# ScalarE's newest tap ahead of its copies, GpSimd's norms ahead of its head work, and a third projection bank in place of a third copy bank

## The chip, the cores and the metric

The program runs on one core of a Trainium2 chip. The engines are TensorE (PE), VectorE (DVE), ScalarE (ACT) and GpSimd (POOL), with SyncE (SP) issuing the DMAs; each runs its own instructions in order and waits on semaphores for the others. The metric is the device time of one launch in microseconds.

## The reference

The input is 16 sequences of 256 tokens by 256 channels, all in f32. Two sandwich layers follow each other: a selective state-space block (SSD) with 32 heads, a state of 64 and a chunk of 128, and a feed-forward layer with two experts, of which each token uses one.

```python
def _L0_attn_ref(u, W_in, z_bias, conv_w, conv_b, D, rms_w, W_out):
    proj = jnp.einsum('bld,ed->ble', u, W_in)
    xBC, z, A_log = jnp.split(proj, [CONV_DIM, CONV_DIM + D_INNER], axis=-1)
    z = z + z_bias
    A_log = -jax.nn.softplus(A_log)
    xp = jnp.pad(xBC, ((0, 0), (D_CONV - 1, 0), (0, 0)))
    conv = conv_b + sum((xp[:, w:w + L, :] * conv_w[:, w] for w in range(D_CONV)))
    xBC = jax.nn.silu(conv)
    x, Bm, Cm = jnp.split(xBC, [D_INNER, D_INNER + NHEADS * D_STATE], axis=-1)
    Y = _ssd(X, A_log, Bm, Cm, CHUNK)
    Y = Y + D[None, None, :, None] * X
    yg = y * jax.nn.silu(z)
    yn = yg * jax.lax.rsqrt(jnp.mean(yg * yg, axis=-1, keepdims=True) + 1e-05) * rms_w
    return jnp.einsum('ble,de->bld', yn, W_out)

x = x + _layernorm(_L0_attn_ref(_layernorm(x, axis=-1), ...), axis=-1)
x = x + _layernorm(_L0_ffn_ref(_layernorm(x, axis=-1), ...), axis=-1)
```

In `_ssd` a head's part within a chunk is `exp(segsum(A))` (a lower triangle of decays) times the scores C B, times X; a state carries one chunk into the next. The convolution has four taps, so a channel's projection is multiplied and shifted four times, and silu follows.

## The kernel before

The 16 sequences go as 8 pairs; a pair is a pass of 512 tokens. Eight passes of the SSD block run one behind another, software-pipelined: a pass's heads are mixed while the next tiles are projected, and the last part of a pass (its second half of outputs, the gate, the output projection, the norm) runs within the next pass. Behind the passes come eight passes of the experts.

A pass has 34 tiles of 128 channels (`TILES`): two of x and 32 of B and C, walked in 32 slots `n`; slots 0 and 1 take an x tile too. All engines' programs are written out by hand, slot by slot, in `one_pass` of each engine, and the order of the code is the order of the queue. The work of one tile:

- TensorE, `project` (line 928; its matmuls are recorded at L913): six matmuls 128x512, the product of high and low parts, into one of two `p_proj` banks. It waits on `s_tap0` until VectorE has read the tile two back for the last time.
- ScalarE, `newest_tap` (L1208): reads the bank, multiplies by tap 3, adds the bias and writes the tile into `bc` (or `xT`).
- VectorE, `taps` (L1619): three times multiply-add from the bank, shifted by 1, 2 and 3 tokens. The order in a slot is: takes of copies, the last tap of the tile before, the tap shifted by 1 (which waits for ScalarE's newest tap), `mix` of a head (L1625), the tap shifted by 2.

Eight tiles make an octet. At `n % 8` = 1 and 2 ScalarE applies silu to pairs of tiles of the octet before (L1217; `silu_x` L1222 and `silu_z` L1230 once a pass). Between functions of different tables ScalarE loads one: a record of 1.28 us.

Heads run behind the octets. GpSimd makes a head's exponents (`decay_exponents`: a subtract, L1386, then the causal mask by `affine_select`, L1390, which waits for its own subtract), ScalarE takes Exp (`decays`, L1244), TensorE computes scores for two heads (`scores`, L990, when VectorE's `mix` has freed `p_g`), VectorE multiplies both (`mix`), and at `n % 4` = 0 TensorE applies four heads to x (`mix_quad`, L1006), which frees their decay buffers. There are eight of these, so GpSimd's subtract of a head waits for the `mix_quad` of the head eight before.

All other products of TensorE go through jobs: transposes of B (`BT`, L1027), states (`ST`, `SX`), outputs from states (`YO`, L1064), transposes of y (`YH`, `YT`), the projections of z and a (`ZA`), the output projection (`OP`), and some more. A list gives their order in a pass; the suffix "-" is work of the pass before. The jobs take the `p_t` banks in turn, three of them, and `wait_bank` makes job k wait until job k-3 has been taken out by its copying engine: ScalarE for BT, XD, XT, ST and CSK (`take`, `copy_out`, L1247), VectorE for the others. The list of the steady passes begins ZA0, ZA1, ZA2, ZA3, BT30-, BT31-, ST3-, and has YH1-, XT0, YO0, YT0-, OP0-, BT10, YT1-, BT11, ST1, OP1- in the middle. Here YH1- and YO0 stand two apart, and so do BT10 and BT11.

Once a pass, GpSimd also normalizes the output of the pass before: `pow_of` (L1402, behind VectorE's variance, L1675), four `norm_out` (L1446) in slots 24 and 25, `add_residual` (L1407) in slot 26. `add_off` (L1440) adds what a state gave, when VectorE has taken it (`take_y_off`, L1634).

ScalarE's order within a slot, before:

```python
for head in last_heads(n, i) + (early_heads(n, i) if n % QH == 0 else []):
    decays(*head)
if n == 3:
    softplus(i)
take_octet(n, i)
...
newest_tap(i, seq(n), n)
...
if n % QT in (1, 2):
    ...
        silu_pairs(i if n > QT else i - 1, q, h)
```

Of the kernel before, what the change touches and what calls it, by code (L numbers as in the profile page):

```python
# [165 lines left out]
def expert_programs(nc, sb, sem, home, x1_dram, b_up, b_down, w_gate, out):  # L166
# [25 lines left out]
    p_x, p_gt = home["p_t"][0:2]  # L192
# [382 lines left out]
def mamba_block(nc, w_hi, w_lo, u_in, xh_hi, xh_lo, w_up, w_down, u, w_tiles, w_za, z_bias, conv_w, conv_b, d_skip, rms_w, w_out, mats, pick, marks, cs_dram, x1_dram, b_up, b_down, w_gate, out):  # L575


    with ExitStack() as ctx:
# [182 lines left out]
        def octet(n, i):  # L761
# [26 lines left out]
        def expert_stage(name):  # L788
# [6 lines left out]
                "bc": bc, "xT": xT, "b_tok": b_tok, "x_pad": x_pad, "p_up": p_proj,  # L795
                "p_dn": [[p_g[0], p_g[1]], [p_t[2], p_y]], "p_t": p_t}
# [112 lines left out]
        def _(pe):  # L909
# [18 lines left out]
            def project(i, m):  # L928

                if not (i == 0 and m < 2):  # L930
                    pe.wait_ge(s_tap0, i * TILES + m - 1)
                if i == 0 and m in (0, TILES // 2):
                    pe.wait_ge(s_wsplit, 4 if m else 2)
                for k in range(KT):
# [3 lines left out]
                    r = split3(p_proj[m % 2][:], w_hi[:, k, cols], w_lo[:, k, cols], xh_hi[:, k], xh_lo[:, k], k, k == KT - 1)  # L938
# [248 lines left out]
        def _(act):  # L1187
            def newest_tap(i, m, n=None):
# [19 lines left out]
                nc.scalar.activation(dst, p_proj[m % 2][:], ACT.Identity, bias=cb[:, m:m + 1],  # L1208
# [94 lines left out]
            def one_pass(i):  # L1303
                first = i == 0
                for n in range(SLOTS):
                    for head in last_heads(n, i) + (early_heads(n, i) if n % QH == 0 else []):
                        decays(*head)
                    if n == 3:
                        softplus(i)
# [11 lines left out]
                    newest_tap(i, seq(n), n)  # L1321
                    for head in early_heads(n, i) if n % QH else []:
                        decays(*head)
                    if n % QT in (1, 2):
# [3 lines left out]
                        if n == QT + 1:  # L1328
# [516 lines left out]
```

## Time and profile before

| | us |
|---|---|
| three runs | 1262.81, 1266.29, 1268.33 |
| median | 1266.29 |
| the profiled execution | 1262.04 |
| its span | 1260.2 |
| the eight passes | about 31 to 980 of the span |
| one middle pass | 122.52 |
| the experts | about 980 to 1260 |

The profile is of one execution. It names an instruction by engine, line and operands: `bc<-p_proj` at L1208 is a newest tap, `bc<-p_proj,cw,bc` at L1619 a later one, `p_t<-...` on TensorE a job. "Idle before, releaser" is the time for which the engine stood still ahead of an instruction, and the instruction whose semaphore ended that. Times of a row are microseconds from the span's start. A steady pass repeats itself to some hundredths, so one pass can be read for all: the one that begins at 384 us.

### The profile page before, as it was taken

The numbers are of one execution on the slowest core, as the hardware profiler recorded it, in microseconds if no ns is written. First come the engines' busy times: TensorE is split into PE (matmuls) and PEld (weight loads), VectorE is DVE, ScalarE is ACT, GpSimd is POOL, SyncE is SP. The second block draws the span as 40 slices with busy tenths as digits, with TensorE's granted clock in tenths as the row PEclk, the third lists the DMA queues.
The fourth block names the chain that finished last, engine by engine and source line by source line (L and its number), as shares of the span: only waits on it lengthen the run. The fifth ranks groups of instructions, "written<-read, shape, count | busy, mean of one in ns | idle before, by whom it ended". The sixth has DMA issues, their size and how long they took to land.

```text
span 1260.2 us, 24759 instructions
## 1 busy us (share of the span) xinstructions
PE 1071.9 (85%) x9264; PEld 841.8 (67%) x9264; DVE 1020.0 (81%) x1889; ACT 784.0 (62%) x1166; POOL 743.0 (59%) x800
## 2 busy tenths in 40 slices
PE   3798889888888888888888888888888789999996
PEld 3566666666666666666666666666666568899995
DVE  7888889888988898789878988889888754776564
ACT  3576676666666666667667666666676662554452
POOL 1167446754685559455936593659365826667765
PEclk9899999999999999899999999999999888999998
DMA  5222123222321332123212221223222431113111
GB/s 206 78 85 68 68 87 109 68 68 95 117 68 54 104 108 80 55 95 102 85 51 96 100 84 62 101 85 104 72 86 70 137 91 35 50 51 89 62 35 50
DMA packets 53415, 104.29 MB, mean 83 GB/s; under 512 B 4656, under 2 KB 35760, under 8 KB 52784
## 3 DMA queue, kind: packets, MB, share of 16 engines
q1 hardware_dynamic: 53296, 102.71, 24.4%
q8 instruction: 74, 1.21, 0.4%
q14 instruction: 45, 0.37, 0.1%
HBM read 93.78 MB, written 8.91 MB: 81 GB/s over the span
## 4 chain that ended last, share of the span: by engine, by line
PE 29%; ACT 23%; POOL 20%; DVE 14%; issue 10%; DMA 2%; POOLq 0%; SPq 0%; ACTq 0%; DVEq 0%
PE p_proj L913 7%; POOL decay L1386 7%; ACT bc L1217 6%; PE p_proj L269 6%; DVE bc L1619 6%; ACT bc L1208 5%; POOL decay L1390 4%; PE p_g L269 3%; POOL u_norm L1446 3%; PE p_g L990 3%; ACT L1217 2%; ACT L1244 2%; PE p_t L269 2%; POOL u_norm L1455 2%; ACT b_tok L1247 2%
## 5 line engine op out<-in xcount | busy, mean ns | idle before, releaser
L1619 DVE SCALAR_TENSOR_TENSOR bc<-p_proj,cw,bc 128x510 f32<-128x510 f32 (+2 forms) x768 | 561.0, 740 | 120.4 <-ACT bc L1208 113.8
L1386 POOL TENSOR_TENSOR decay<-cs_rows,cs_tok 128x512 f32<-128x512 f32 x256 | 269.7, 1054 | 208.8 <-PE p_y L1006 165.0
L1208 ACT ACTIVATE bc<-p_proj,cb,cw 128x512 f32<-128x512 f32 x256 | 197.5, 771 | 157.9 <-PE p_proj L913 157.9
L913 PE MATMUL p_proj<-xh_hi,w_hi 128*128 128x512 f32 x544 | 244.0, 449 | 59.2 <-DVE bc L1619 42.5
L1244 ACT ACTIVATE decay<-decay 128x512 f32<-128x512 f32 x256 | 158.8, 627 | 146.5 <-POOL decay L1390 144.9
L913 PE MATMUL p_proj<-xh_hi,w_lo 128*128 128x512 f32 x544 | 217.6, 400 | 0.0
L913 PE MATMUL p_proj<-xh_lo,w_hi 128*128 128x512 f32 x544 | 217.4, 400 | 0.0
L1390 POOL TENSOR_SCALAR_AFFINE_SELECT decay<-decay 128x512 f32<-128x512 f32 x256 | 164.5, 642 | 59.6 <-POOL decay L1386 59.6
L1625 DVE TENSOR_TENSOR decay<-p_g,decay 128x512 f32<-128x512 f32 x256 | 174.2, 681 | 12.9 <-PE p_g L990 12.8
L913 PEld LDWEIGHTS p_proj<-xh_hi,w_hi 128*128 128x128 f32 x544 | 103.7, 191 | 121.0 <-DVE bc L1619 69.7
L990 PEld LDWEIGHTS p_g<-bc 64*128 64x128 f32 x2048 | 128.4, 191 | 79.1 <-issue 78.8
L990 PE MATMUL p_g<-bc 64*128 64x128 f32 x2048 | 152.0, 288 | 32.7 <-DVE decay L1625 32.4
L1217 ACT ACTIVATE bc<-bc 128x1024 f32<-128x1024 f32 x128 | 127.9, 1049 | 0.4
L913 PEld LDWEIGHTS p_proj<-xh_hi,w_lo 128*128 128x128 f32 x544 | 104.3, 192 | 24.9
L913 PEld LDWEIGHTS p_proj<-xh_lo,w_hi 128*128 128x128 f32 x544 | 104.7, 193 | 12.4
L1440 POOL TENSOR_TENSOR xd<-xd,y_off 128x256 f32<-128x256 f32 x32 | 23.5, 734 | 94.4 <-DVE y_off L1634 94.4
L477 DVE TENSOR_TENSOR w_lo<-xT,w_hi 128x512 fp32r<-128x512 f32 x64 | 48.8, 762 | 34.0 <-ACT w_hi L363 33.8
L1006 PE MATMUL p_y<-decay,x_pad 128*32 128x128 f32 x2048 | 69.4, 276 | 0.0
L1027 PE MATMUL p_t<-mats_sb,bc 128*128 128x128 f32 x256 | 43.3, 294 | 23.7 <-ACT bc L1217 23.7
L358 ACT ACTIVATE xT<-p_proj,bu 128x512 f32<-128x512 f32 x64 | 44.1, 688 | 31.0 <-PE p_proj L269 28.4
L1006 PEld LDWEIGHTS p_y<-decay,x_pad 128*32 128x32 f32 x2048 | 52.2, 110 | 10.0 <-issue 6.7
L1027 PEld LDWEIGHTS p_t<-mats_sb,bc 128*128 128x128 f32 x256 | 28.4, 146 | 40.6 <-issue 21.2
(168 smaller groups left out, 2042.1 us busy)
## 6 DMA issues: line engine op xcount, KB each, us to landing
cs_rows<-sums SPq DMA_DIRECT2D x128, 512.0 KB, 3.7
bc<-w_tiles SPq DMA_DIRECT2D x4, 1088.0 KB, 8.5
x_in<-u SPq DMA_DIRECT2D x8, 512.0 KB, 5.2
z_raw<-u SPq DMA_DIRECT2D x8, 512.0 KB, 4.0
x_dram<-u_norm SPq DMA_DIRECT2D x8, 512.0 KB, 3.3
x_in<-x_dram SPq DMA_DIRECT2D x8, 512.0 KB, 4.3
bc<-x_dram SPq DMA_DIRECT2D x8, 512.0 KB, 4.9
out<-bc SPq DMA_DIRECT2D x7, 512.0 KB, 3.2
```

The source lines that it names most:

```text
L269: r = nc.tensor.matmul(out_, x, y, start=(first and m == 0), stop=(last and m == 2))
L913: r = nc.tensor.matmul(out, x, y, start=(k == 0 and m == 0), stop=(last and m == 2))
L990: r = nc.tensor.matmul(p_g[e][:, c * P:(c + 1) * P], bc[rows, tb, c * P:(c + 1) * P], bc[rows, tb + 1, c * P:(c + 1) * P], start=True, sto ...
L1006: r = nc.tensor.matmul(p_y[32 * k:32 * (k + 1), c * P:(c + 1) * P], x_pad[:, at:at + 32], decay[:, (QUAD * t + k) % NL, c * P:(c + 1) * P] ...
L1027: r = nc.tensor.transpose(t[:, (2 * j + b) * P:(2 * j + b + 1) * P], bc[:, tb, 2 * b * P:(2 * b + 1) * P], ident)
L1208: nc.scalar.activation(dst, p_proj[m % 2][:], ACT.Identity, bias=cb[:, m:m + 1], scale=cw[:, m, TAPS - 1:TAPS]).then_inc(s_tap3, 1)
L1217: nc.scalar.activation(v, v, ACT.Silu).then_inc(s_silu, 1)
L1244: nc.scalar.activation(decay[:, g % NL], decay[:, g % NL], ACT.Exp).then_inc(s_exp, 1)
L1386: pool.tensor_tensor(v, row, cs_tok[:, i % 2, :, g].unsqueeze(2).broadcast_to([P, NBC, P]), ALU.subtract).then_inc(s_sub, 1)
L1390: pool.affine_select(out=v, in_=v, compare_op=ALU.is_ge, fill=-1e30, base=0, pattern=[[0, NBC], [1, P]], channel_multiplier=-1).then_inc(s ...
L1619: nc.vector.scalar_tensor_tensor(out=d3[:, :, shift:], in0=src[:, :, :SEQ - shift], scalar=cw[:, m, w:w + 1], in1=d3[:, :, shift:], op0=AL ...
L1625: nc.vector.tensor_tensor(decay[:, g % NL], p_g[g % 2][:], decay[:, g % NL], ALU.mult).then_inc(s_m, 1)
```

## The change

- The eight PSUM banks are dealt out anew: three `p_proj` instead of two, two `p_t` instead of three. `project` waits for the last tap of the tile three back; a job waits for the job two back. The experts use two of the projection banks and take the third where they had `p_t[2]`.
- ScalarE: at `n % 8` = 3 the newest tap stands first in the slot, ahead of softplus, copies and `silu_z` (which moves from the end of slot 18 into slot 19, behind the tap). The early heads' decays at `n % 8` = 0 stand behind the slot's taps instead of ahead of them. Softplus stands behind the copy of its slot. `silu_x` moves from slot 9, behind its silu pair, to slot 10, ahead of it.
- GpSimd: of the heads of one slot all subtracts are done first, then all masks, and heads other than the first two of an octet come a slot earlier. The power, the norms and the residual move: `norm_out` in slots 23 and 24 instead of 24 and 25, the residual in slot 25, and `add_off` behind them in its slot instead of ahead.
- VectorE: the sum of softplus is done at the beginning of slot 4, not at the end of slot 3.

```diff
-        p_proj = [ps("p_proj0"), ps("p_proj1")]
+        p_proj = [ps("p_proj0"), ps("p_proj1"), ps("p_proj2")]
         p_g = [ps("p_g0"), ps("p_g1")]
         p_y = ps("p_y")
-        p_t = [ps("p_t0"), ps("p_t1"), ps("p_t2")]
+        p_t = [ps("p_t0"), ps("p_t1")]
...
-            k = place(name, i) - len(p_t)
-            if k >= 0:
-                wait_taken(eng, jobs_of(i)[k], i)
-            elif i != 0:
-                wait_taken(eng, jobs_of(i - 1)[k], i - 1)
-            elif JOBS_AHEAD + k >= 0:
-                eng.wait_ge(s_tdone["dve"], JOBS_AHEAD + k + 1)
+            k = place(name, i)
+            if k >= 2:
+                wait_taken(eng, jobs_of(i)[k - 2], i)
+            else:
+                eng.wait_ge(s_tdone["dve"], taken_before("dve", i) + (k - 1))
...
-                if not (i == 0 and m < 2):
-                    pe.wait_ge(s_tap0, i * TILES + m - 1)
+                if i * TILES + m >= len(p_proj):
+                    pe.wait_ge(s_tap0, i * TILES + m + 1 - len(p_proj))
...
                 for n in range(SLOTS):
-                    for head in last_heads(n, i) + (early_heads(n, i) if n % QH == 0 else []):
+                    for head in last_heads(n, i):
                         decays(*head)
-                    if n == 3:
-                        softplus(i)
+                    tap_first = n % QT == 3
+                    if tap_first:
+                        newest_tap(i, seq(n), n)
+                    if n == 2 * QT + 3:
+                        silu_z(i)
                     take_octet(n, i)
                     if n == NEXT + 1:
                         take_early_x(i)
                     if n - 1 in X_TOKENS:
                         take_x(i, X_TOKENS.index(n - 1))
+                    if n == 3:
+                        softplus(i)
                     if n == 6:
                         take_cs_beyond(i)
                     if n in (12, 24):
                         take_off(i, n // HALF)
                     if n < XT:
                         newest_tap(i, 2 * n)
-                    newest_tap(i, seq(n), n)
-                    for head in early_heads(n, i) if n % QH else []:
+                    if not tap_first:
+                        newest_tap(i, seq(n), n)
+                    for head in early_heads(n, i):
                         decays(*head)
+                    if n == QT + 2:
+                        silu_x(i)
                     if n % QT in (1, 2):
                         q, h = (n // QT - 1) % QUADS, n % QT - 1
...
-                        if n == QT + 1:
-                            silu_x(i)
-                        if n == 2 * QT + 2:
-                            silu_z(i)
...
             def exponents_at(n, i):
                 now = [head for head in exp_heads(n, i) if head[1] % QH == 0]
-                soon = [head for head in exp_heads(n + 1, i) if head[1] % QH]
+                soon = [head for head in exp_heads(n + 1, i) if head[1] % QH == 1]
+                soon += [head for head in exp_heads(n + 2, i) if head[1] % QH > 1]
                 for head in now + soon:
-                    decay_exponents(*head)
+                    exponent(*head)
+                for head in now + soon:
+                    causal(*head)
...
-                    add_off(n, i)
                     if not first:
                         if n == 23:
                             pow_of(rstd2[:], ve2[:], s_ln2pow, s_ln2, i * 9, i)
-                        if n in (24, 25):
-                            norm_out(i - 1, n - 24)
-                        if n == 26:
+                        if n in (23, 24):
+                            norm_out(i - 1, n - 23)
+                        if n == 25:
                             add_residual(i - 1)
+                    add_off(n, i)
...
+                    if n == 4:
+                        softplus_sum(i)
                     if n == SLOTS - 1:
                         take_norm(i)
                     taps(i, m, 2)
                     if n and now:
                         mix(*now)
                     taps(i, m, 1)
-                    if n == 3:
-                        softplus_sum(i)
```

The order that results, on ScalarE from the second silu pair of slot 18 to the tap of slot 20; the copies into `b_tok` are BT10 and then BT11, `z_silu` is `silu_z`. Before:

```order
L1217 ACTIVATE bc<-bc 128x1024 x2
L1230 ACTIVATE z_silu<-z_raw 128x1024
L1247 ACTIVATE b_tok<-p_t 128x512
L1208 ACTIVATE bc<-p_proj,cb,cw 128x512
L1244 ACT_TABLE_LOAD
L1244 ACTIVATE decay<-decay 128x512
L1247 ACTIVATE b_tok<-p_t 128x512
L1208 ACTIVATE bc<-p_proj,cb,cw 128x512
```

After:

```order
L1219 ACTIVATE bc<-bc 128x1024 x2
L1210 ACTIVATE bc<-p_proj,cb,cw 128x512
L1232 ACTIVATE z_silu<-z_raw 128x1024
L1249 ACTIVATE b_tok<-p_t 128x512
L1246 ACT_TABLE_LOAD
L1246 ACTIVATE decay<-decay 128x512
L1249 ACTIVATE b_tok<-p_t 128x512
L1210 ACTIVATE bc<-p_proj,cb,cw 128x512
```

The tap of slot 19 has moved ahead of `silu_z` and of the copy of BT10.

On TensorE, at the transposes of BT11 in the same place (the waits of each instruction stand in brackets). Before:

```order
L1027 MATMUL p_t<-mats_sb,bc 128x128 [waits s_silu,s_tdone_dve]
L1027 MATMUL p_t<-mats_sb,bc 128x128 x3
L1006 MATMUL p_y<-decay,x_pad 32x128 [waits s_m]
L1006 MATMUL p_y<-decay,x_pad 32x128 x15
L913 MATMUL p_proj<-xh_hi,w_hi 128x512 [waits s_tap0]
```

After:

```order
L1029 MATMUL p_t<-mats_sb,bc 128x128 [waits s_silu,s_tdone_act]
L1029 MATMUL p_t<-mats_sb,bc 128x128 x3
L1008 MATMUL p_y<-decay,x_pad 32x128 [waits s_m]
L1008 MATMUL p_y<-decay,x_pad 32x128 x15
L915 MATMUL p_proj<-xh_hi,w_hi 128x512 [waits s_tap0]
```

The order is as it was; the bank that BT11 waits for is now one that ScalarE empties (`s_tdone_act`, the copy of BT10), where it was one that VectorE empties.

On GpSimd, slots 23 to 25, from `add_off` (`xd<-xd,y_off`) over the power (`rstd`) and heads 16 and 17 (`decay`) to the norms (`u_norm`). Before:

```order
L1440 TENSOR_TENSOR xd<-xd,y_off 128x2x128 [waits s_xadd,s_tdone_dve]
L1402 TENSOR_TENSOR rstd<-ve,mhalf 128x4 [waits s_ln2]
L1386 TENSOR_TENSOR decay<-cs_rows,cs_tok 128x512 [waits s_y,s_csrow0]
L1390 AFFINE_SELECT decay<-decay 128x512 [waits s_sub]
L1386 TENSOR_TENSOR decay<-cs_rows,cs_tok 128x512 [waits s_y]
L1390 AFFINE_SELECT decay<-decay 128x512 [waits s_sub]
L1446 TENSOR_SCALAR u_norm<-u_norm,mv,rstd 128x256 [waits s_ln2pow]
```

After:

```order
L1415 TENSOR_TENSOR rstd<-ve,mhalf 128x4 [waits s_ln2]
L1459 TENSOR_SCALAR u_norm<-u_norm,mv,rstd 128x256 [waits s_ln2pow]
L1459 TENSOR_SCALAR u_norm<-u_norm,mv,rstd 128x256
L1453 TENSOR_TENSOR xd<-xd,y_off 128x2x128 [waits s_xadd,s_tdone_dve]
L1394 TENSOR_TENSOR decay<-cs_rows,cs_tok 128x512 [waits s_y,s_csrow0]
L1394 TENSOR_TENSOR decay<-cs_rows,cs_tok 128x512 [waits s_y]
L1400 AFFINE_SELECT decay<-decay 128x512 [waits s_sub] x2
L1459 TENSOR_SCALAR u_norm<-u_norm,mv,rstd 128x256 [waits s_ln2pow]
```

The power and half of the norms have moved ahead of `add_off` and of the two heads, and the heads' subtracts stand together.

## Rows read from the trace of the kernel before

**Rows 1.** The page's first part: busy time, share of the span, instructions of each engine.

```profile
PE 1071.9 (85%) x9264; PEld 841.8 (67%) x9264; DVE 1020.0 (81%) x1889; ACT 784.0 (62%) x1166; POOL 743.0 (59%) x800
```

**Rows 2.** Waits by group: engine, line, waited for, us in total, times, longest.

```profile
DVE bc L1619 <- ACT bc L1208: 113.8, 117, 3.5
```

**Rows 3.** One middle pass as a window: busy time of each engine, TensorE's clock, DMA.

```profile
384.17:506.69 122.52, 104.68 (x984) 78.86 (x983) 107.37 (x191) 82.94 (x123) 74.76 (x86) 1.00 0.26 85
```

**Rows 4.** VectorE in the timeline: start, duration, instruction, idle before it and releaser.

```profile
163.84 0.75 DVE L1619 SCALAR_TENSOR_TENSOR bc<-p_proj,cw,bc 128x510 f32<-128x510 f32 x1 [1.15 <-ACT bc L1208]
...
384.17 0.75 DVE L1619 SCALAR_TENSOR_TENSOR xT<-p_proj,cw,xT 128x510 f32<-128x510 f32 x1 [0.54 <-ACT xT L1208]
...
402.36 0.75 DVE L1619 SCALAR_TENSOR_TENSOR bc<-p_proj,cw,bc 128x510 f32<-128x510 f32 x1 [3.50 <-ACT bc L1208]
...
408.88 0.75 DVE L1619 SCALAR_TENSOR_TENSOR bc<-p_proj,cw,bc 128x510 f32<-128x510 f32 x1 [0.19 <-ACT bc L1208]
...
419.67 0.75 DVE L1619 SCALAR_TENSOR_TENSOR bc<-p_proj,cw,bc 128x510 f32<-128x510 f32 x1 [1.10 <-ACT bc L1208]
...
438.96 0.69 DVE L1650 TENSOR_TENSOR y_sum<-p_t,z_silu 128x512 f32<-128x512 f32 x1
...
472.20 0.16 DVE L1675 TENSOR_TENSOR ve<-mv,ms 128x4 f32<-128x4 f32 x1
...
478.09 0.75 DVE L1619 SCALAR_TENSOR_TENSOR bc<-p_proj,cw,bc 128x510 f32<-128x510 f32 x1 [1.68 <-ACT bc L1208]
...
490.46 0.75 DVE L1619 SCALAR_TENSOR_TENSOR bc<-p_proj,cw,bc 128x510 f32<-128x510 f32 x1 [0.99 <-ACT bc L1208]
...
658.15 0.75 DVE L1619 SCALAR_TENSOR_TENSOR bc<-p_proj,cw,bc 128x510 f32<-128x510 f32 x1 [1.63 <-ACT bc L1208]
```

**Rows 5.** ScalarE in the timeline, pass from 384 us.

```profile
391.27 0.78 ACT L1208 ACTIVATE bc<-p_proj,cb,cw 128x512 f32<-128x512 f32 x1 [2.27 <-PE p_proj L913]
...
456.70 1.04 ACT L1230 ACTIVATE z_silu<-z_raw 128x1024 f32<-128x1024 f32 x1
...
457.64 0.58 ACT L1247 ACTIVATE b_tok<-p_t 128x512 f32<-128x512 f32 x1
...
478.33 0.63 ACT L1244 ACTIVATE decay<-decay 128x512 f32<-128x512 f32 x1 [0.28 <-POOL decay L1390]
```

**Rows 6.** TensorE in the timeline, the pass from 384 us and the first pass.

```profile
27.84 0.62 PE L913 MATMUL p_proj<-xh_hi,w_hi 128*128 128x512 f32 x1 [4.14 <-DVE xT L1619]
...
404.90 0.64 PE L1043 MATMUL p_t<-b_tok,x_dec 128*32 128x128 f32 x16 [2.98 <-ACT b_tok L1247]
...
439.08 0.84 PE L1064 MATMUL p_t<-bc,states 128*64 128x128 f32 x11 [0.28 <-DVE states L1607]
...
457.86 0.66 PE L1027 MATMUL p_t<-mats_sb,bc 128*128 128x128 f32 x4
...
461.47 0.65 PE L1043 MATMUL p_t<-b_tok,x_dec 128*32 128x128 f32 x16 [0.35 <-ACT b_tok L1247]
...
463.56 0.40 PE L913 MATMUL p_proj<-xh_hi,w_hi 128*128 128x512 f32 x1
...
479.58 1.16 PE L990 MATMUL p_g<-bc 64*128 64x128 f32 x16 [1.48 <-DVE decay L1625]
...
483.09 0.63 PE L1027 MATMUL p_t<-mats_sb,bc 128*128 128x128 f32 x4 [0.50 <-ACT bc L1217]
```

**Rows 7.** GpSimd in the timeline, slots 23 to 25 of the pass from 384 us.

```profile
472.80 0.73 POOL L1440 TENSOR_TENSOR xd<-xd,y_off 128x256 f32<-128x256 f32 x1 [5.52 <-DVE y_off L1634]
...
473.48 1.04 POOL L1402 TENSOR_TENSOR rstd<-ve,mhalf 128x4 f32<-128x4 f32 x1
...
474.50 1.05 POOL L1386 TENSOR_TENSOR decay<-cs_rows,cs_tok 128x512 f32<-128x512 f32 x1
...
477.66 0.63 POOL L1390 TENSOR_SCALAR_AFFINE_SELECT decay<-decay 128x512 f32<-128x512 f32 x1 [0.23 <-POOL decay L1386]
...
478.29 4.84 POOL L1446 TENSOR_SCALAR u_norm<-u_norm,mv,rstd 128x256 f32<-128x256 f32 x4
```

More of the change, by code:

```diff
@@ L191, in expert_programs @@
     p_up, p_dn = home["p_up"], home["p_dn"]
-    p_x, p_gt = home["p_t"][0:2]
+    p_x, p_gt = home["p_t"]
     f_small, f_bu, f_wgt = sem("f_small"), sem("f_bu"), sem("f_wgt")
@@ L690, in bank @@
             ahead = jobs_before(i)
-            return (ahead + place(name, i)) % len(p_t)
+            return (ahead + place(name, i)) % 2
         def jobs_of(i):
@@ L750, in exp_heads @@
         def exp_heads(n, i):
-            return exp_heads(0, i + 1) if n == SLOTS else last_heads(n, i) + early_heads(n, i)
+            return exp_heads(n - SLOTS, i + 1) if n >= SLOTS else last_heads(n, i) + early_heads(n, i)
         def quad_at(n, i):
@@ L768, in octet, with proj_bank @@
             return (i - 1 if tag else i), q, v, tag
+        def proj_bank(i, m):
+            return p_proj[(i * TILES + m) % len(p_proj)]
         def tile_of(n):
@@ L794, in mamba_block @@
         home = {"w_hi": w_hi, "w_lo": w_lo, "xh_hi": xh_hi, "xh_lo": xh_lo, "x_in": u_in, "ident": ident, "mhalf": mhalf,
-                "bc": bc, "xT": xT, "b_tok": b_tok, "x_pad": x_pad, "p_up": p_proj,
-                "p_dn": [[p_g[0], p_g[1]], [p_t[2], p_y]], "p_t": p_t}
+                "bc": bc, "xT": xT, "b_tok": b_tok, "x_pad": x_pad, "p_up": p_proj[0:2],
+                "p_dn": [[p_g[0], p_g[1]], [p_proj[2], p_y]], "p_t": p_t}
         on_sync, on_tensor, on_scalar, on_gpsimd, on_vector = expert_programs(nc, sb, sem, home, x1_dram, b_up, b_down, w_gate, out)
@@ L937, in project @@
                     cols = slice(m * P, (m + 1) * P)
-                    r = split3(p_proj[m % 2][:], w_hi[:, k, cols], w_lo[:, k, cols], xh_hi[:, k], xh_lo[:, k], k, k == KT - 1)
+                    r = split3(proj_bank(i, m)[:], w_hi[:, k, cols], w_lo[:, k, cols], xh_hi[:, k], xh_lo[:, k], k, k == KT - 1)
                 r.then_inc(s_proj, 1)
@@ L1207, in newest_tap @@
                 act.wait_ge(s_proj, i * TILES + m + 1)
-                nc.scalar.activation(dst, p_proj[m % 2][:], ACT.Identity, bias=cb[:, m:m + 1],
+                nc.scalar.activation(dst, proj_bank(i, m)[:], ACT.Identity, bias=cb[:, m:m + 1],
                                      scale=cw[:, m, TAPS - 1:TAPS]).then_inc(s_tap3, 1)
@@ L1373, in _, with decay_view, exponent @@
             pool.wait_ge(s_init, 4)
-            def decay_exponents(i, g):
+            def decay_view(g):
+                return decay[:, g % NL].rearrange("p (c l) -> p c l", c=NBC)
+            def exponent(i, g):
                 if g % 2 == 0:
@@ L1383, in decay_exponents, with causal @@
                     pool.wait_ge(s_y, i * NQUAD + g // QUAD - 1)
-                v = decay[:, g % NL].rearrange("p (c l) -> p c l", c=NBC)
                 row = cs_rows[:, (i * PIECES + g // 2) % RING, g % 2].rearrange("p (c l) -> p c l", c=NBC)
-                pool.tensor_tensor(v, row, cs_tok[:, i % 2, :, g].unsqueeze(2).broadcast_to([P, NBC, P]),
+                pool.tensor_tensor(decay_view(g), row, cs_tok[:, i % 2, :, g].unsqueeze(2).broadcast_to([P, NBC, P]),
                                    ALU.subtract).then_inc(s_sub, 1)
+            def causal(i, g):
                 pool.wait_ge(s_sub, i * SLOTS + g + 1)
                 pool.sem_inc(s_held, 1)
-                pool.affine_select(out=v, in_=v, compare_op=ALU.is_ge, fill=-1e30, base=0,
+                pool.affine_select(out=decay_view(g), in_=decay_view(g), compare_op=ALU.is_ge, fill=-1e30, base=0,
                                    pattern=[[0, NBC], [1, P]], channel_multiplier=-1).then_inc(s_mask, 1)
@@ L1615, in taps @@
                 d3 = dst.rearrange("p (b t) -> p b t", b=2)
-                src = p_proj[m % 2][:].rearrange("p (b t) -> p b t", b=2)
+                src = proj_bank(i, m)[:].rearrange("p (b t) -> p b t", b=2)
                 before, done = {2: (s_tap3, s_tap2), 1: (s_tap2, s_tap1), 0: (s_tap1, s_tap0)}[w]
```

## The prediction

> **What bounds the kernel now.** The page's first part comes first [rows 1]: TensorE is busy for 85% of the span, VectorE for 81%, ScalarE and GpSimd for about 60%. No engine is full, so a time can only come out of one stage's waits. Of the waits by group I took VectorE's greatest: its taps wait for ScalarE's newest taps, 113.8 us in 117 waits [rows 2]. The reader should see that the engine with the tightest row of work, VectorE, stalls for one thing nearly always: the newest tap, which ScalarE writes. I therefore follow one middle pass, 122.52 us long from the xT tap of one to that of the next [rows 3], by VectorE's stalls and by what each stalled tap was late for. The stalls of the other steady passes repeat these to some hundredths, so one pass stands for the seven that have a pass before them; the first has no norms to write, and the experts behind the passes are nearly untouched. The large stalls [rows 4] are 0.54 at the xT tap (384.17), 3.50 at slot 3 (402.36), 1.10 at slot 8 (419.67), 1.68 at slot 24 (478.09) and 0.99 at slot 28 (490.46). The change aims at several of these. What decides is what is late next at each of them.
>
> **Part 1, ScalarE's order at a pass's start, and the third projection bank.** The decay of slot 0 now comes behind that slot's two taps, so the 0.54 at the xT tap goes. With three banks the projection of the next tile no longer waits for the last tap of the tile two back, so the tap of slot 1 (391.27, it waited 2.27 for TensorE) [rows 5] could come earlier; but ZA2, between them on TensorE, now waits until VectorE has taken ZA0 (two p_t banks, not three). I work out 390.4, that is -0.9. At slot 3 ScalarE has two silu pairs, two softplus functions with two table loads, and a copy in a row. The tap goes ahead of softplus and copy, so the 3.50 leaves slot 3; but the tap of slot 4 stands behind the same instructions, and the block's sum is unchanged: 3.50 is now waited for one slot later. TensorE's idle 2.98 for the copy of the BT31- job (404.90) [rows 6] stays too. Part 1 gives -0.9 at slot 4, and little more can be had of it: the taps of slots 5 to 7 are paced by TensorE.
>
> **Part 2, paired decay heads on GpSimd.** A mask waits 0.23 behind its own subtract. With both subtracts first, that gap is filled: a pair's second mask ends about 0.5 earlier, its first about 1.0 - 0.23 = 0.8 later (a subtract takes 1.05, a mask 0.63 [rows 7]). At slot 8 the tap no longer waits for decay 0, so the 1.10 at 419.67 goes, and the tap of slot 9 sits behind decay 1, which is 0.5 earlier. There the gain adds up to about -1.3; then `silu_x`, now behind the tap of slot 10, delays the XD transposes, and at slot 12 some -0.8 is left, on VectorE -0.65. At slot 14 YO0 must wait until VectorE has taken YH1-, because these two jobs now share a bank: the `y_sum` take (0.69) stands right behind the states copy for which YO0 already waited (438.96 and 439.08) [rows 4, 6]. So some 0.5 is given back, and at `mix_quad` of slot 16 -0.2 is left. With it the first mask of the pair at slot 16 is 0.6 later, the second 0.7 earlier; ScalarE has taps, squares and a table load around them, and the tap of slot 17, behind both decays, is at about -0.1.
>
> **Part 3, slots 18 to 21.** Before, the BT10 copy (457.64) [rows 5] stands behind `silu_z` (456.70) and ahead of the tap (458.12). BT11 goes on TensorE at 457.86 [rows 6]: it needed only its silus and, with three banks, a much older job. After, it shares its bank with BT10, so it waits for ScalarE's copy of BT10, which now stands behind the tap and `silu_z`: 456.70 + 0.68 (a tap's 0.78, as at 391.27, less the 0.10 by which records overlap) + 0.94 (from `silu_z` to the next start) + 0.58 (copy) = 458.90. BT11 is 1.0 late, and with it `mix_quad`, the next projection and ST1, which waited 0.35 for ScalarE anyway (461.47) [rows 6]. 1.0 - 0.35 = 0.65 stays; with the -0.1 that came in, tap 21 is at +0.5 to +0.6. Nothing covers this: TensorE has no other work ready, and VectorE's stall there was ended by TensorE's projection.
>
> **Part 4, slots 23 to 28: the norms.** Before, at slot 23 GpSimd does `add_off` (472.80, it waited 5.52 for VectorE's `y_off`), the power, then subtract 16, mask 16, subtract 17, mask 17 (ends 478.29), and only then the four `norm_out` of 4.84 [rows 7]. On ScalarE, mask 16 releases decay 16, behind it is the tap of slot 24 (VectorE's stall of 1.68); mask 17 releases decay 17 (478.33, which waited 0.28 for it) [rows 5], behind it are the tap of slot 25, a table load and the silus that BT20 needs. The tap of slot 24 now goes ahead of decay 16, so the 1.68 leaves slot 24 and everything hangs on head 17. After, the power and half of `norm_out` stand ahead of `add_off` and all that follows. They can't slip into GpSimd's idle 5.52: the power needs VectorE's variance, whose last step starts at 472.20 [rows 4], the moment before `y_off` itself. So: 472.45 + 1.04 (power) + 0.23 + 2.42 (half of 4.84) = 476.14; + 0.68 (`add_off`) = 476.82; two subtracts at 1.05 = 478.92; two masks at 0.61 (0.63 less the overlap) = 480.14. Against 478.29 that is +1.85. It falls wholly on the chain decay 17, tap 25, silus, BT20. BT20 waited 0.50 for ScalarE's silu (483.09) [rows 6], so it comes 1.85 later, and from there to the projection for slot 28 TensorE runs without a gap, so VectorE's tap there (490.46), which waited 0.99 for it, is 1.8 later; what VectorE won at slot 24 it waits for at slots 25, 26 and 28. From slot 28 to the next pass VectorE has no wait until the xT tap, so nothing is won back. What the earlier norm frees (GpSimd ends norm and residual sooner) nobody waits for.
>
> **The sum for a pass.** +0.55 (part 3, with what parts 1 and 2 leave) + 1.8 (part 4) = about +2.4, since both `y_off` and the variance move with VectorE, so the two add. Seven passes: +16.5; the first pass, which has no norms and no BT10 before it, about -1 from parts 1 and 2; experts within 1 either way. So +16, on the profiled execution's own 1262.0: 1278. The median of the runs shown, 1266.3, is 4.25 above that execution, so by it 1282. I take 1280.
>
> The bounds: what I can't see is how wide the cover is. For part 4 the lower end is nothing (if the wait at decay 17 had an earlier cause), the upper end 2.42 + 0.23 + 0.68 = 3.3. For part 3 nothing to 1.0. I take the values worked out above, as the rows stand in one unbroken chain there.
>
> **The rivals.**
> Faster: the gains of part 1 and 2 survive, because BT11 and YO0 find their bank already free and VectorE never waits for head 17. Then each pass keeps about -1.35, the greatest gain that I found within it: 8 x 1.35 = 11, so 1251 to 1255. For it: the waits of [rows 2] are on a producer one step back, and a third bank lets that producer run ahead. Against it: the two waits are on instructions that the order puts late by more than a microsecond, and GpSimd's order at slot 23 has no slack, its `add_off` having waited for VectorE. The Trainium skill, "Perfetto Trace Analysis", section "Optimization Strategy", says that the same gap repeating can mean too few buffers for the next tile. By that rule the third projection bank would give this rival's time; that the projections' waits for VectorE end at the tap, and the copies' at two banks, is the trace's answer, which speaks for the other side.
>
> Same: only one of the two costs bites. Only part 3: 0.55 x 7 - 1 = +3, so 1265 to 1269. With part 4 alone it is 1.7 x 7 - 1 = +11, 1273 to 1277, which is close to my forecast and counted with it.
>
> Slower still: the TensorE clock. Before BT20 in slot 25, TensorE now idles in pieces: 1.48 until the scores, whose bank VectorE's mix of slot 24 frees, and 0.50 until BT20 (479.58 and 483.09) [rows 6]. After, that mix is early with the tap of slot 24 (by up to 1.68), so scores and the next projection are done by about 480.5, and BT20 stands at 484.9: one idle stretch of 4.4. After an idle of 4.14 (27.84) [rows 6] the projection's first matmul ran 0.62, where it takes 0.40 at full clock (463.56): the 1.2 GHz level. After the 2.98 of slot 4 three of the seven passes fell, which shows as the stall at slot 5: 1.15 (163.84), 1.63 (658.15) and a third between them in time, instead of 0.19 (408.88) [rows 4]. A fall costs 1.0 to 1.4 by these two: 7 x 1.4 = +10 at most, so 1285 to 1292. The Trainium skill, "TensorE: Matmul & The Clock Gate", Part 1, has the slow clock as the default that activity releases; by it, this rival is the likelier the longer TensorE's waits become, and the row at 27.84 agrees with its 0.62.
>
> **How the numbers follow.** My forecast, 1273 to 1285: 0.50. Clock falls as well, 1285 to 1295: 0.17. Only one cost, or both but small, 1260 to 1273: 0.18. Faster than 1260: 0.15. The likeliest time is 1280. The range leaves out most of the faster rival and the end of the clock's: 1262 to 1295, some 0.8. Half a per cent (6.3 us) is what a measurement of this kernel can tell from none: faster 0.15, same 0.18, slower 0.67.
>
> **What would show it.** In the changed kernel's trace: the stall of 3.50 one slot later and as long; no stall at the xT tap and slot 8; the BT11 transposes waiting for ScalarE's BT10 copy for about 1 us; `norm_out` in two halves of 2.42 around the pair of heads 16 and 17, mask 17 ending 1.85 later in the pass, and VectorE's stall gone at slot 24, with one of 2.5 to 3 at slot 25; passes of 124.9 instead of 122.5. It is wrong if passes are 121 or less, if decay 17 doesn't wait for GpSimd, or if a projection still waits for the tap two tiles back. If mask 17 is late by 1.85 and the pass is not longer, TensorE had slack that I took for a chain.

## The result and the profile after

| | us |
|---|---|
| the kernel before, four runs | 1266.16 (1262.81 to 1268.33) |
| the changed kernel, four runs | 1298.36 (1297.56 to 1303.07) |
| ratio | 1.0264, 95% interval 1.0231 to 1.0298 |
| profiled executions | 1262.04 before, 1297.91 after; spans 1260.2 and 1296.1 |

The changed kernel is 2.6% slower, 32 us. The forecast was slower, but 1280 with a range to 1295.

The page's first part, after (to set beside [rows 1]):

```profile
PE 1077.5 (83%) x9264; PEld 855.4 (66%) x9264; DVE 1021.5 (79%) x1889; ACT 785.5 (61%) x1166; POOL 736.7 (57%) x800
```

No engine has more instructions than before; TensorE's 5.6 us more fit matmuls at a lower clock: the granted clock is 0.958 over the span, where it was 0.976. Waits by group (engine, line, waited for: us in total, times, longest):

```profile
ACT bc L1210 <- PE p_proj L915: 294.8, 180, 8.0
...
DVE bc L1632 <- ACT bc L1210: 143.8, 117, 3.2
...
PE p_t L1029 <- ACT bc L1219: 65.3, 32, 4.3
```

VectorE's wait of [rows 2], 113.8 us in 117, is 143.8 in as many: 30 of the 36 us by which the span grew. Two steady passes as windows (PE, PEld, DVE, ACT and POOL busy, then TensorE's clock):

```profile
268.25:395.81 127.56, 105.58 (x984) 80.60 (x983) 107.41 (x191) 83.18 (x123) 73.97 (x86) 0.97 0.26 83
395.81:524.88 129.07, 107.01 (x984) 81.33 (x983) 107.57 (x191) 83.30 (x123) 73.96 (x86) 0.96 0.24 81
```

122.52 at clock 1.00 in [rows 3]; here 127.56 to 130.33 in the six passes from 137.92 to 910.11, at 0.95 to 0.97. Before, those six were 122.46 to 125.15, mean 123.55; after, the mean is 128.70. That is 5.15 a pass, where 2.4 were forecast.

VectorE in the pass from 395.81 (slots 4, 5, 12, 20, 25 and 28):

```profile
416.79 0.75 DVE L1632 SCALAR_TENSOR_TENSOR bc<-p_proj,cw,bc 128x510 f32<-128x510 f32 x1 [2.81 <-ACT bc L1210]
...
422.76 0.75 DVE L1632 SCALAR_TENSOR_TENSOR bc<-p_proj,cw,bc 128x510 f32<-128x510 f32 x1 [2.42 <-ACT bc L1210]
...
447.71 0.75 DVE L1632 SCALAR_TENSOR_TENSOR bc<-p_proj,cw,bc 128x510 f32<-128x510 f32 x1 [1.37 <-ACT bc L1210]
...
478.13 0.75 DVE L1632 SCALAR_TENSOR_TENSOR bc<-p_proj,cw,bc 128x510 f32<-128x510 f32 x1 [1.26 <-ACT bc L1210]
...
497.07 0.75 DVE L1632 SCALAR_TENSOR_TENSOR bc<-p_proj,cw,bc 128x510 f32<-128x510 f32 x1 [2.30 <-ACT bc L1210]
...
509.25 0.75 DVE L1632 SCALAR_TENSOR_TENSOR bc<-p_proj,cw,bc 128x510 f32<-128x510 f32 x1 [1.56 <-ACT bc L1210]
```

Against [rows 4] the stalls at the xT tap, slot 3, slot 8 and slot 24 are gone. In their place stand 2.81 at slot 4 (the old 3.50), 2.42 at slot 5 (0.19 in a clean pass before), 1.37 at slot 12 (0.10), 1.26 at slot 20 (none), 2.30 at slot 25 (none) and 1.56 at slot 28 (0.99); slots 26 and 27, not shown, have 1.20 and 1.06 (none and 0.27). TensorE in the same pass: ZA2, ST3- and what follows, BT11, BT20 and what follows:

```profile
400.04 0.40 PE L915 MATMUL p_t<-za_hi,xh_hi 128*128 128x288 f32 x1 [1.95 <-DVE a_log L1592]
...
416.23 1.08 PE L1045 MATMUL p_t<-b_tok,x_dec 128*32 128x128 f32 x16 [3.00 <-ACT b_tok L1249]
...
419.50 0.63 PE L915 MATMUL p_proj<-xh_lo,w_hi 128*128 128x512 f32 x1
...
473.96 0.66 PE L1029 MATMUL p_t<-mats_sb,bc 128*128 128x128 f32 x4 [1.29 <-ACT b_tok L1249]
...
500.50 0.91 PE L1029 MATMUL p_t<-mats_sb,bc 128*128 128x128 f32 x4 [4.26 <-ACT bc L1219]
...
501.64 0.63 PE L915 MATMUL p_proj<-xh_lo,w_hi 128*128 128x512 f32 x1
```

BT11 waits 1.29 for the BT10 copy. BT20 waits 4.26 in one piece. Behind both ST3- and BT20 the projection's matmuls take 0.63, where 0.40 is the row of [rows 6]: the clock is at the lower of its two levels there. This is called a fall below. ScalarE ahead of BT11, and GpSimd ahead of mask 17:

```profile
471.70 0.78 ACT L1210 ACTIVATE bc<-p_proj,cb,cw 128x512 f32<-128x512 f32 x1 [0.17 <-PE p_proj L915]
...
472.37 1.04 ACT L1232 ACTIVATE z_silu<-z_raw 128x1024 f32<-128x1024 f32 x1
...
473.32 0.58 ACT L1249 ACTIVATE b_tok<-p_t 128x512 f32<-128x512 f32 x1
```

```profile
488.13 1.04 POOL L1415 TENSOR_TENSOR rstd<-ve,mhalf 128x4 f32<-128x4 f32 x1 [5.31 <-DVE ve L1688]
...
489.38 2.43 POOL L1459 TENSOR_SCALAR u_norm<-u_norm,mv,rstd 128x256 f32<-128x256 f32 x2 [0.22 <-POOL rstd L1415]
...
491.78 0.73 POOL L1453 TENSOR_TENSOR xd<-xd,y_off 128x256 f32<-128x256 f32 x1
...
492.47 2.06 POOL L1394 TENSOR_TENSOR decay<-cs_rows,cs_tok 128x512 f32<-128x512 f32 x2
...
494.48 1.23 POOL L1400 TENSOR_SCALAR_AFFINE_SELECT decay<-decay 128x512 f32<-128x512 f32 x2
...
495.70 2.42 POOL L1459 TENSOR_SCALAR u_norm<-u_norm,mv,rstd 128x256 f32<-128x256 f32 x2
```

From the variance to the end of the two masks it is 488.13 to 495.71, 7.58; before, from 472.45 to 478.29, 5.84 [rows 7]. The 1.74 more are the forecast's 1.85.

### The profile page after: what moved, and what is told of

It is laid out like the page before. It is cut to its first block, busy times and chain, and to the rows that moved or that the text cites. A ratio compares the mean times of both kernels' runs of the same rounds, so it can differ in the third digit from the quotient of the medians.

```text
span 1296.1 us, 24760 instructions
## 1 busy us (share of the span) xinstructions
PE 1077.5 (83%) x9264; PEld 855.4 (66%) x9264; DVE 1021.5 (79%) x1889; ACT 785.5 (61%) x1166; POOL 736.7 (57%) x800
## 4 chain that ended last, share of the span: by engine, by line
PE 42%; ACT 20%; DVE 20%; issue 11%; POOL 5%; DMA 2%; ACTq 0%; SPq 0%; POOLq 0%; DVEq 0%
PE p_proj L915 13%; DVE bc L1632 9%; PE p_proj L269 7%; ACT bc L1219 5%; ACT bc L1210 5%; PE p_g L992 4%; PE p_y L1008 3%; ACT L1219 3%; PE p_g L269 3%; DVE decay L1638 2%; PE p_t L1029 2%; PE p_t L915 2%; PE p_t L1066 2%; POOL decay L1394 2%; ACT decay L1246 1%
## 5 line engine op out<-in xcount | busy, mean ns | idle before, releaser
L1632 DVE SCALAR_TENSOR_TENSOR bc<-p_proj,cw,bc 128x510 f32<-128x510 f32 (+2 forms) x768 | 561.1, 740 | 152.0 <-ACT bc L1210 143.8
L915 PE MATMUL p_proj<-xh_lo,w_hi 128*128 128x512 f32 x544 | 221.2, 407 | 0.0
L915 PE MATMUL p_proj<-xh_hi,w_lo 128*128 128x512 f32 x544 | 220.6, 406 | 0.0
L992 PEld LDWEIGHTS p_g<-bc 64*128 64x128 f32 x2048 | 132.4, 196 | 85.1 <-issue 81.7
L992 PE MATMUL p_g<-bc 64*128 64x128 f32 x2048 | 155.9, 293 | 36.3 <-DVE decay L1638 35.9
L1246 ACT ACTIVATE decay<-decay 128x512 f32<-128x512 f32 x256 | 155.0, 623 | 41.3 <-POOL decay L1400 40.9
L1400 POOL TENSOR_SCALAR_AFFINE_SELECT decay<-decay 128x512 f32<-128x512 f32 x256 | 159.6, 636 | 30.8 <-POOL decay L1394 30.8
L915 PEld LDWEIGHTS p_proj<-xh_hi,w_hi 128*128 128x128 f32 x544 | 106.9, 196 | 49.6 <-issue 23.7
L915 PEld LDWEIGHTS p_proj<-xh_lo,w_hi 128*128 128x128 f32 x544 | 107.3, 197 | 13.7
```

The costliest lines, as they stand in the source:

```text
L915: r = nc.tensor.matmul(out, x, y, start=(k == 0 and m == 0), stop=(last and m == 2))
L992: r = nc.tensor.matmul(p_g[e][:, c * P:(c + 1) * P], bc[rows, tb, c * P:(c + 1) * P], bc[rows, tb + 1, c * P:(c + 1) * P], start=True, sto ...
L1246: nc.scalar.activation(decay[:, g % NL], decay[:, g % NL], ACT.Exp).then_inc(s_exp, 1)
L1400: pool.affine_select(out=decay_view(g), in_=decay_view(g), compare_op=ALU.is_ge, fill=-1e30, base=0, pattern=[[0, NBC], [1, P]], channel_m ...
L1632: nc.vector.scalar_tensor_tensor(out=d3[:, :, shift:], in0=src[:, :, :SEQ - shift], scalar=cw[:, m, w:w + 1], in1=d3[:, :, shift:], op0=AL ...
```

## The experiments

Times are medians; differences to the kernel before are taken to the one run beside them on the same chip, 1264.8; those to the changed kernel are to the 1298.36 above, measured apart from them. Two questions: which part of the change costs, and how much of it is order and how much is clock.

**Parts undone: e1, e2, e4.**

```diff
# e1, GpSimd's order back
+                    add_off(n, i)
                     if not first:
-                        if n in (23, 24):
-                            norm_out(i - 1, n - 23)
-                        if n == 25:
+                        if n in (24, 25):
+                            norm_out(i - 1, n - 24)
+                        if n == 26:
                             add_residual(i - 1)
-                    add_off(n, i)
# e2, banks back (and the waits that go with them)
-        p_proj = [ps("p_proj0"), ps("p_proj1"), ps("p_proj2")]
+        p_proj = [ps("p_proj0"), ps("p_proj1")]
-        p_t = [ps("p_t0"), ps("p_t1")]
+        p_t = [ps("p_t0"), ps("p_t1"), ps("p_t2")]
```

> The changed kernel with GpSimd's norms, residual and add_off back in their old slots and order, all else as changed. Theory A (costs add up: norms ahead of heads 16 and 17 put BT20 late by 1.75 us a pass, and the 4.26 us in which TensorE then stands idle drop its clock, another 1.4; BT11's wait and a clock fall at slot 5 stay): 7 x 3.15 = 22 us less than the changed kernel, 1274 to 1279. Theory B (the bank swap is the cause, the norms ride on it): less than 8 us gained, 1290 or more.

Measured: 1278.24 (1274.42 to 1279.17), ratio to before 1.0108 (1.0091 to 1.0125). The norms' place was worth 20 of the 32 us, as theory A said (22).

> The changed kernel with two projection banks and three copy banks as before, all else as changed. Theory A: BT11 no longer waits for the BT10 copy (about 1 us a pass), the clock falls at slot 5 in about three passes of seven again (2 us each): 7 + 8 = 15 us less, 1281 to 1288; the norms' cost and the fall at BT20 stay, 3 us a pass. Theory B (the bank swap is the cause): within 5 us of the kernel before, 1262 to 1271. Third view (the third projection bank helps by itself): no gain or a loss, 1298 or more.

Measured: 1294.55 (1292.04 to 1295.55), ratio 1.0232 (1.0214 to 1.0249). Only 4 less than the changed kernel: all three expected times were wrong. BT11 does have its bank back: from slot 17 to slot 20 VectorE loses 0.15 in the pass shown below, and 1.24 in the changed kernel's pass from 395.81. But:

```profile
519.18:648.07 128.89, 109.35 (x984) 82.28 (x983) 107.52 (x192) 83.11 (x123) 74.13 (x86) 0.95 0.25 81
```

The clock is at 0.95, as low as in the changed kernel: with two projection banks too it falls behind ST3- (in six of the seven steady passes) and behind BT20, which still waits 4.0 (in all seven), and at slot 10 in four passes, where the changed kernel has two such falls. Over the seven passes either kernel has 17 falls. Why slot 10 falls more often here is not settled.

> The changed kernel with banks and norms both as before: only ScalarE's order, the paired heads and the sum of softplus stay changed. Theory A (these parts take away the stalls at the xT tap and slot 8 and add nothing): 0 to 9 us less than the kernel before, 1257 to 1266. Rival (the tap ahead of silu_z and of the copies delays BT10, BT00 and XD, which costs more than the stall that goes): 1268 to 1275.

Measured: 1264.03 (1260.29 to 1273.34), ratio 1.0006 (0.9982 to 1.0029): no difference to the kernel before. Its runs spread over 13 us. With e1 and e2 this makes a square: the bank swap costs 1278.24 - 1264.03 = 14 with the norms in the old place and 4 with them in the new; the norms cost 1294.55 - 1264.03 = 31 with the old banks and 20 with the new. The prices don't add, so theory A's sum of parts isn't enough.

**Unread matmuls: e3 and e5.** TensorE writes 128x512 products into the bank of the job whose inputs it waits for; the job then overwrites it. (e6, e7, e10 and e12 also have some ahead of slot 25's projection, in BT20's bank.) Nothing else in the program changes.

```diff
+            def keep_busy(t, count):
+                for _ in range(count):
+                    nc.tensor.matmul(t[:], w_hi[:, 0, 0:P], xh_hi[:, 0], start=True, stop=True)
             def b_transposes(i, q, h, body, tag):
                 t = open_job(f"BT{q}{h}{tag}", body)
+                keep_busy(t, ...)
                 pe.wait_ge(s_silu, i * NT + 4 * q + 2 * h + 2)
```

> The changed kernel; TensorE does 14 matmuls of 128x512 into BT20's own free bank ahead of its wait for silu, and 10 ahead of ST3-'s wait for the BT31- copy, which the job then overwrites: work that is added and nothing else, about 3.3 and 2.4 us that fit into the idle stretches. Theory A (the clock falls because TensorE stands idle there, and costs 1.4 at BT20 and 2 to 2.5 at slot 5 in every pass): 7 x 3.5 = 24 us less, 1272 to 1278, no low clock in the passes. Rival (the low clock hides beside waits for ScalarE and VectorE): within 5 us of the changed kernel, 1294 to 1303.

Measured: 1281.36 (1279.39 to 1283.24), ratio 1.0130. 17 us less than the changed kernel with more work on TensorE: the low clock is a cause, no symptom. It is less than the 24 expected, since the clock now falls at another place, slot 10, in each of the seven passes:

```profile
433.14 0.63 PE L1035 MATMUL p_t<-mats_sb,bc 128*128 128x128 f32 x4 [1.48 <-ACT bc L1227]
...
434.75 1.09 PE L977 MATMUL p_t<-mats_sb,xT 128*128 128x128 f32 x4 [0.98 <-ACT xT L1232]
...
435.49 0.78 PE L915 MATMUL p_proj<-xh_hi,w_hi 128*128 128x512 f32 x1
```

BT00 and XD wait 1.48 and 0.98 with 0.6 of work between them, and the projection behind them starts at 0.78.

> The changed kernel with matmuls that nobody reads (128x512, into the job's own free bank, overwritten by the job) at five places where TensorE waits in each pass: ST3- 10, BT00 5, XD 3, BT10 5, BT20 16. Theory A (what is over 1280 in the changed kernel is the low clock; the order itself costs about 2.4 us a pass as forecast): no low clock left in the passes, passes of about 125, 1270 to 1278. Rival (the two places filled before gave all that the clock can give back): 1279 to 1284.

Measured: 1276.74 (1272.33 to 1278.26), ratio 1.0081 (1.0054 to 1.0108). Windows of two passes:

```profile
388.48:513.22 124.74, 111.90 (x1023) 85.83 (x1022) 107.39 (x191) 83.07 (x123) 74.02 (x86) 1.00 0.25 84
513.22:639.44 126.22, 113.43 (x1023) 87.03 (x1022) 107.30 (x191) 83.08 (x123) 74.03 (x86) 0.99 0.25 83
```

One pass ran wholly at the full clock: 124.74, that is 2.2 to 2.3 over the clean passes before (122.46 and 122.52). This is the price of the changed order alone, read from one pass. The unread matmuls don't add to it where it could be seen: behind them BT20 still waits 0.55 for its silu. The other passes had one fall, behind ZA2's wait of 1.95, which can't be filled this way because ZA2 waits for its bank, and were 0.9 to 1.6 longer. "No low clock left" was wrong.

**The clock in the kernel before, and what ScalarE's order is worth without it: e6 and e7.**

> The kernel before with such unread matmuls at its own idle places: ST3- 10, BT00 2, and 4 ahead of the projection of slot 25. Theory A: its three falls at slot 5 and one at slot 25 cost 1.3 to 2.6 us each, so 5 to 9 less, 1256 to 1260. Rival (the falls hide beside ScalarE's chain at slots 4 and 5): within 3 us of the kernel before.

Measured: 1256.18 (1255.44 to 1258.11), ratio 0.9926 (0.9906 to 0.9946). Filling idle time alone makes the kernel before 0.7% faster; its pass from 505.13 is 122.41 where the same pass before was 125.15:

```profile
505.13:627.54 122.41, 109.02 (x1003) 82.34 (x1002) 107.31 (x191) 82.95 (x123) 74.64 (x86) 1.00 0.26 86
```

Two falls stayed, both behind the scores of slot 25; their passes were only 0.4 and 0.1 longer than the clean one before (122.86 and 122.60).

> The changed kernel with banks and norms both as before (only ScalarE's order and the paired heads changed), with such unread matmuls: ST3- 10, BT00 5, XD 3, BT10 5, slot 25's projection 7, BT20 4. Theory A (ScalarE's order and the paired heads do save stalls, and the low clock, twice a pass, takes the gain): 1245 to 1255. Rival (they save nothing that lasts to the pass's end, clock or not): 1258 to 1265.

Measured: 1254.37 (1253.23 to 1254.55), ratio 0.9909 (0.9888 to 0.9930), in the expected range, but theory A's reason is only half right:

```profile
381.81:504.33 122.52, 112.30 (x1018) 85.02 (x1017) 108.17 (x191) 83.08 (x123) 73.95 (x86) 1.00 0.26 86
```

At full clock this pass is as long as the clean pass before. Against the clean pass before, VectorE's taps are 1.05 ahead at slot 8 and 1.36 at slot 10, and level at slot 12; what is saved at slots 16 and 24 is lost again at slots 17 and 26. So the rival's sentence holds for the passes: what these parts save doesn't last to a pass's end.

**One part alone on the kernel before: e9, e11, e12.**

> The kernel before with three projection banks and two copy banks, nothing else. Theory A (a third projection bank lets TensorE run ahead and then stand idle in one piece, and BT11 and YO0 wait for their bank): 6 to 14 us more than the kernel before, 1271 to 1279. Rival (the third bank by itself helps, and only the new ScalarE order makes it wait): 1255 to 1265.

Measured: 1280.64 (1278.27 to 1282.48), ratio 1.0116 (1.0090 to 1.0142). Three projection banks and two copy banks, alone, cost 16 us. TensorE at slots 9, 17 and 25, and the pass:

```profile
428.13 1.16 PE L992 MATMUL p_g<-bc 64*128 64x128 f32 x16 [2.00 <-DVE decay L1627]
...
457.01 1.16 PE L992 MATMUL p_g<-bc 64*128 64x128 f32 x16 [1.97 <-DVE decay L1627]
...
488.28 1.29 PE L992 MATMUL p_g<-bc 64*128 64x128 f32 x16 [3.31 <-DVE decay L1627]
```

```profile
389.85:516.25 126.40, 107.31 (x983) 82.12 (x982) 107.65 (x192) 83.03 (x123) 74.63 (x86) 0.96 0.24 83
```

Before, the waits at slots 24 and 25 were 1.38 ahead of a projection and 1.48 ahead of the scores (the latter in [rows 6]). With a third bank the projection no longer waits, and both become one wait of 3.31 ahead of the scores, for the same VectorE instruction as the 1.48. Behind it the clock falls in all seven steady passes, and so it does behind ST3-. The third fall of a pass stands behind a wait of 2.0 at slot 17 in five passes and at slot 9 in the other two; in the pass shown, slot 9's 2.00 left the clock up and slot 17's 1.97 did not. How much of the 16 us is order and how much clock was not separated.

> The kernel before with GpSimd's norms, residual and add_off in their new places, nothing else. Theory (2.4 to 3 us of norms ahead of the masks of heads 16 and 17, each mask behind its own subtract): mask 17 2.3 later, 16 us over the kernel before, and the low clock at BT20 where it falls: 1278 to 1290. Rival (only together with the new ScalarE order does the chain hang on head 17): 1265 to 1272.

Measured: 1284.91 (1282.59 to 1286.67), ratio 1.0157 (1.0134 to 1.0180). VectorE at slot 24:

```profile
491.44 0.75 DVE L1619 SCALAR_TENSOR_TENSOR bc<-p_proj,cw,bc 128x510 f32<-128x510 f32 x1 [3.98 <-ACT bc L1208]
```

3.98 for 1.68: the 2.3 forecast for this order, to a tenth, and passes of 125.16 to 127.40. The norms cost without the new ScalarE order too. Part of the 20 us is the clock: it falls behind the scores of slot 25 in all seven steady passes and behind ST3- in six, and the pass of 125.16 is the one with a single fall.

> As e11 with unread matmuls in TensorE's idle places (ST3- 10, BT00 2, slot 25's projection 6, BT20 6). Theory (order and clock add up): the order's share alone, 7 x 2.3 = 16 us over the kernel before with such matmuls (1256), 1270 to 1275. Rival (the norms' cost is mostly the low clock): 1258 to 1265.

Measured: 1281.21 (1280.58 to 1282.68), ratio 1.0131 (1.0109 to 1.0152). Both expectations missed, and for the clock it is inconclusive: the long idle stretch stands ahead of the scores, where no job's bank is open, so I hadn't filled it, and the clock fell there in all seven steady passes:

```profile
487.57 1.58 PE L994 MATMUL p_g<-bc 64*128 64x128 f32 x16 [3.76 <-DVE decay L1634]
```

Nor were the six matmuls ahead of BT20 free: BT20 doesn't wait for anything else in this order, and came 1.5 later in the pass than in e11's pass with a single fall.

**A version that beats both: e10.** e7 with `silu_x` where it was:

```diff
-                    if n == QT + 2:
-                        silu_x(i)
                     if n % QT in (1, 2):
                         ...
                             silu_pairs(i if n > QT else i - 1, q, h)
+                        if n == QT + 1:
+                            silu_x(i)
```

> The kernel of e7 (ScalarE's order and paired heads, old banks and norms, unread matmuls at idle places) with silu_x back in slot 9 behind its silu pair. Theory (the gain of slot 8 is lost at slot 12 because silu_x stands behind the tap of slot 10 and holds XD and the projection behind it): VectorE at slot 12 0.5 to 0.7 earlier, 2 to 5 us less than e7, 1249 to 1253. Rival (the loss at slot 12 is TensorE's own row of work): as e7, 1253 to 1256.

Measured: 1251.64 (1251.33 to 1252.20), ratio 0.9896 (0.9878 to 0.9915).

```profile
381.63:503.76 122.13, 112.09 (x1018) 85.07 (x1017) 108.07 (x191) 83.01 (x123) 74.00 (x86) 1.00 0.26 86
```

VectorE is 0.4 earlier than in e7 at slot 12, somewhat less than expected, and the pass is 0.4 shorter than the clean pass before; 7 x 0.4 is the gain over e7. Of the 13 us to the kernel before, some 9 are clock (e6) and 2.7 the place of `silu_x`. The other 1.8, e7 against e6, lie mostly behind the sixth steady pass and are not explained here.

## Why the prediction was wrong

**The order's price: right as a sum, in part by luck.** +2.4 a pass was forecast; the one pass of the changed kernel's order at full clock has +2.2 to +2.3 (e5). In that pass VectorE is 1.1 late at slot 21, where 0.5 to 0.6 was forecast, and 2.8 late at slot 28. What makes up for it is the 0.54 at the xT tap: part 1 says that it goes, but the sum left it out. With no more falls than the kernel before has, this order would have given about 1278 to 1282.

**The clock: the step that failed.** I had it as a rival with a chance of 0.17, at one place (BT20), at 1.0 to 1.4 a fall, and left it out of the predicted time. It is 20 of the 36 us by which the span grew. The mechanism at BT20 was as described: an idle stretch of 4.26 (forecast 4.4), 0.63 behind it. What was missed, and what it adds up to:

- A fall costs more than the stall next to it, and I had left the largest out. I read 1.15 and 1.63 at slot 5; the third of these stalls is 2.42. By slot 8 VectorE was 1.3, 1.6 and 2.7 late in these three passes, where my price by the stalls was 1.0 to 1.4. So the steady passes do not repeat to hundredths, as I had written: I read a clean one for all seven, and three were not clean. The stall and its pass, before:

```profile
533.92 0.75 DVE L1619 SCALAR_TENSOR_TENSOR bc<-p_proj,cw,bc 128x510 f32<-128x510 f32 x1 [2.42 <-ACT bc L1208]
```

```profile
506.69:631.84 125.15, 107.48 (x984) 80.63 (x983) 107.38 (x191) 83.04 (x123) 74.78 (x86) 0.97 0.25 84
```

- The clock falls at two places in every steady pass: behind ST3- in all seven (three before), and behind BT20 in all seven (before, one fall in slot 25). With one at ZA2 and two at slot 10 the clock's records in the trace have 17 falls in these passes, and 4 in the kernel before. The one at ST3-, where I had written that the 2.98 stays, I had taken as the same before and after.
- By the mean of the six passes, 128.70 = 122.5 + 2.3 (order) + 3.9, where before it is 123.55 = 122.5 + 1.05. The 3.9 is what remains when the order is taken off, and e5 bears it out as clock: unread matmuls take 2.9 off the mean pass (125.83), and the falls that stay there cost 0.9 to 1.6. The difference in clock, 2.9 x 7 = 20 us, and the order, 16, are the 36 us of the spans.

The Trainium skill, "TensorE: Matmul & The Clock Gate", Part 1, has the slow clock as the default state and activity as what releases it. The runs agree: matmuls that nobody reads take 17 us off the changed kernel (e3) and 8.6 off the kernel before (e6). I had cited it for the rival only, where it bore on the sum.

**Part 1.** Slot 3's stall moved to slot 4 as said (2.81, with 0.82 ahead of the sum of softplus), and the block's sum stayed. The tap of slot 1 won 0.3, not 0.9: ZA2 waits 1.95. Why the same wait at ST3-, 2.98 to 3.00, dropped the clock in three passes of seven before and in seven here is not settled; that TensorE's waits are joined by the third bank is one reading, but e2, e4 and e11, with two, have it in six of seven.

**Part 2.** -1.3 at slot 9 was right at full clock (-1.33 in e5's clean pass). Of -0.65 at slot 12 only -0.2 was left there, since XD behind `silu_x` holds the projection of slot 11 more than I had taken; e10 shows it, with 0.4 back. YO0's wait for YH1- cost little: 0.2 at slot 15. My list of large stalls had left out 1.34 at slot 10 (426.48) and 1.09 at slot 16 (448.17).

**Part 3.** +0.65 forecast; in the clean pass of e5 VectorE loses 1.3 at slot 20 and has 0.3 of it back at slot 21: +1.0. The 0.3 is about the 0.35 that I took off for ST1's old wait, which is gone. The term that was too small is BT11's lateness: I had 1.0, and it waits 1.29.

**Part 4.** Mask 17 +1.74 for 1.85; from slot 21 to slot 28 +1.7 for 1.8 at full clock (e5), and in the changed kernel itself 2.8 to 4.2, the fall behind BT20 among it. By e1 and e11 the whole, order and clock, is 20 us.

**The rivals.** Faster through a third bank: refuted by e9, the bank swap alone costs 16. The Trainium skill's rule in "Perfetto Trace Analysis", section "Optimization Strategy", that a repeating gap can mean too few buffers, doesn't describe these gaps: the projection's wait went, and TensorE waited for the scores instead, 3.31 in one piece for 1.38 and 1.48. Only one cost: both bite, part 3 with 1.0 and part 4 with 1.7 in e5's clean pass; e9 and e11, at 16 and 20 us, hold falls besides. Slower still through the clock: this is what happened, at more places and prices than I gave it.

## What to carry to other kernels

Where an engine with a gated clock waits in pieces, a buffer or an order that joins the pieces into one wait can cost more than the wait: price the matmuls behind it at the lower clock, in every pass, and follow TensorE's own lateness rather than the next stall. Work put ahead of a mask, on an engine that looks idle by its busy share, is paid nearly in full where the mask ends a chain (here 1.74 and 1.7 for 1.85). And a filler of unread matmuls in a bank that stands open is a cheap test of whether a loss is order or clock, sometimes a gain by itself, as long as the work behind it still has to wait (e12).

## What was not expected of the hardware

The clock fell behind idle stretches of 2.0 (e9, ahead of the scores, at slot 17 in five passes and at slot 9 in two) and of 1.48 and 0.98 with 0.6 of work between (e3, slot 10); and the same stretch of 2.98 to 3.00 at ST3- dropped it in three of seven passes in one kernel and in all in another. What a fall costs depends on the place: 1.3 to 2.7 by slot 8 behind ST3- in the kernel before, 0.1 to 0.4 of a pass behind the scores of slot 25 in e6. Adding 16 to 39 matmuls to a pass made it shorter (e3, e5 to e7).
